# Two more projections ahead of the first attention step, and the first q pack on a second DMA queue

## The diff under test

FIRST grows by k1 and q1, and the slot list of batch 0 becomes that of the other batches, in which slot 0 is k2 and slots 1 to 3 are output projections of a batch before (none for batch 0). SyncE issues the packs of k1 and q1 ahead of the spill of x1. The pack of q0 is issued by GpSimd, with its quarters in another order and a semaphore of its own; what waited for the count of all q packs now waits for that semaphore and a count lower by one pack.

```diff
-FIRST = (("v", 0), ("v", 1), ("k", 0), ("q", 0), ("v", 2), ("v", 3))
-FIRST_SLOTS = [("k", 1, 0), ("q", 1, 0), ("k", 2, 0)] + SLOTS[3:]
+FIRST = (("v", 0), ("v", 1), ("k", 0), ("q", 0), ("v", 2), ("v", 3), ("k", 1), ("q", 1))
...
+        packed_q0 = sem("packed_q0")
...
             pack("k", 0, 0)
-            pack("q", 0, 0)
+            pack("k", 0, 1)
+            pack("q", 0, 1)
             spill_x1(0)
...
             for t in range(NT):
                 layer_norm_rstd(0, 0, t, y_mv, y_eps, y_rstd)
+            for half, split, parts in ((0, stage_hi["q"], (1, 0)), (1, stage_lo["q"], (3, 2))):
+                pool.wait_ge(split, 1)
+                for part in parts:
+                    pool.dma_start(f32(qp[part * HD:(part + 1) * HD, 0, :, :]).rearrange("p j n -> p (j n)"),
+                                   f32(stage["q"][half][:, :])).then_inc(packed_q0, 16)
...
                 if t == 0 and heads[0] == 0:
-                    for m in "kq":
-                        pe.wait_ge(packed[m], 64 * (NT * b + g + 1))
+                    pe.wait_ge(packed["k"], 64 * (NT * b + g + 1))
+                    pe.wait_ge(packed_q0, 64)
+                    need(pe, packed["q"], 64 * (NT * b + g))
...
-                    need(act, packed[kind], 64 * (NT * b + i))
+                    if kind == "k":
+                        need(act, packed["k"], 64 * (NT * b + i))
+                    elif NT * b + i > 0:
+                        act.wait_ge(packed_q0, 64)
+                        need(act, packed["q"], 64 * (NT * b + i - 1))
                     copy(stage[kind][0][:, :], ps[:, :]).then_inc(stage_hi[kind], 1)
```

More of the change, by code:

```diff
@@ L62 @@
 ACT_COPIES_3 = (1, 4, 5, 6)
-def slot_of(b, s):
-    return (FIRST_SLOTS if b == 0 else SLOTS)[s]
 def act_copies(b, s):
@@ L341, in is_live @@
         def is_live(slot, first, last):
-            rel = (FIRST_SLOTS if first else SLOTS)[slot][2]
+            rel = SLOTS[slot][2]
             return not (rel < 0 and first) and not (rel > 0 and last)
@@ L434, in batch @@
                 for s in range(STEPS):
-                    kind, i, rel = slot_of(b, s)
+                    kind, i, rel = SLOTS[s]
                     if s >= 12 and not last:
@@ L1327, in batch @@
                     if s > 0:
-                        (kind, i, rel), there = slot_of(b, s - 1), is_live(s - 1, first, last)
+                        (kind, i, rel), there = SLOTS[s - 1], is_live(s - 1, first, last)
                     else:
```

## What the kernel has to compute

```python
# 16 batches, N = 512 nodes, H = 512, 4 experts, 16 heads of 32
def layer0(x, adj):                       # expert chosen per batch from the mean of x
    W = expert_w[argmax(x.mean(1) @ router_w + router_b)]
    out = adj @ (x @ W)
    y = (out - mean_e) * rsqrt(var_e + 1e-5) * gamma_e + beta_e   # statistics over an expert's batches
    return relu(y)
def layer1(x, adj):                       # bias = adj + adj
    q, k, v = heads(x @ Wq.T), heads(x @ Wk.T), heads(x @ Wv.T)
    p = softmax(q @ k.T * H**-0.5 + 2 * adj)   # all-zero rows give 0
    return merge(p @ v) @ Wo.T
x = layernorm(x + layer0(x, adj))
x = layernorm(x + layer1(x, adj))
```

## The kernel as it stood

| what | value |
|---|---|
| median of 3 runs | 2211.37 us |
| profiled execution, its own time | 2215.36 us |
| its span | 2213.5 us |
| TensorE busy (PE) | 2121.2 us, 96% |
| VectorE busy (DVE) | 1591.0 us, 72% |
| ScalarE busy (ACT) | 1564.9 us, 71% |
| GpSimd busy (POOL) | 302.1 us, 14% |
| chain that ended last: PE / ACT / DVE / DMA | 74% / 7% / 7% / 1% |

### One profiled run, no edit

The page is one execution under the profiler, slowest core; times in us unless marked ns, Lnnn a source line. Parts: engine busy times, 40 slices in busy tenths (PEclk is TensorE's granted clock), DMA queues, the critical chain, the costliest instruction groups (busy, mean ns, idle before and its releaser), DMA issues.

```text
span 2213.5 us, 42478 instructions
## 1 busy us (share of the span) xinstructions
PE 2121.2 (96%) x14627; PEld 1689.7 (76%) x14627; DVE 1591.0 (72%) x4047; ACT 1564.9 (71%) x3501; POOL 302.1 (14%) x660
## 2 busy tenths in 40 slices
PE   6999999689999999999999999999999999999996
PEld 5778887467777777777777777777777777777774
DVE  5887878356767676767676767676767676868675
ACT  3544443277878787878787878787878787878784
POOL 0000000110202020202020202020202020202011
PEclk9999999799999999999999999999999999999999
DMA  6444343477777777777777877777778777777761
GB/s 224 159 161 159 119 165 135 98 103 129 137 133 136 134 135 133 137 133 137 132 137 132 138 133 139 129 140 132 136 129 140 136 134 134 135 135 134 132 101 45
DMA packets 149008, 297.18 MB, mean 134 GB/s; under 512 B 14514, under 2 KB 14546, under 8 KB 148690
## 3 DMA queue, kind: packets, MB, share of 16 engines
q1 hardware_dynamic: 137490, 256.97, 62.1%
q0 software_dynamic: 11328, 37.76, 6.1%
HBM read 110.12 MB, written 50.33 MB: 72 GB/s over the span
## 4 chain that ended last, share of the span: by engine, by line
PE 74%; ACT 7%; DVE 7%; issue 3%; DMA 1%; SPq 0%; POOL 0%; DVEq 0%; ACTq 0%; POOLq 0%
PE bank L637 26%; PE bank L683 17%; PE bank L667 11%; PE bank L652 9%; PE bank L574 5%; PE bank L557 5%; ACT prob L908 4%; DVE prob L1246 2%; ACT probT L810 2%; DVE z L1211 1%; PE bank L675 1%; PE bank L609 1%; DVE st_ln L1204 1%; DMA qp<-stage_q 1%; ACT v L882 1%
## 5 line engine op out<-in xcount | busy, mean ns | idle before, releaser
L1246 DVE CUSTOM_DVE_ANT_0 prob<-bank,adj_sb 128x512 f32<-128x512 f32 x1024 | 658.0, 686 | 156.8 <-PE bank L652 155.0
L908 ACT ACTIVATE prob<-prob,neg_max 128x512 f32<-128x512 f32 x1024 | 731.6, 724 | 20.2 <-DVE neg_max L1255 15.9
L810 ACT ACTIVATE probT<-bank 128x512 f32<-128x512 f32 x824 | 455.4, 594 | 323.3 <-PE bank L683 320.9
L683 PE MATMUL bank<-ident,prob 128*128 128x128 f32 x4096 | 544.1, 275 | 8.2 <-ACT probT L810 8.2
L683 PEld LDWEIGHTS bank<-ident,prob 128*128 128x128 f32 x4096 | 467.3, 141 | 109.1 <-issue 46.1
L652 PE MATMUL bank<-kp,qp 128*128 128x512 f32 x1024 | 349.4, 423 | 24.7 <-DMA qp<-stage_q 11.5
L1260 DVE COPY probT<-bank 128x512 f32<-128x512 f32 x200 | 136.4, 685 | 231.9 <-PE bank L683 231.9
L667 PE MATMUL bank<-probT,v 128*32 128x256 f32 x4096 | 247.6, 382 | 6.8 <-DVE probT L1260 6.8
L652 PEld LDWEIGHTS bank<-kp,qp 128*128 128x128 f32 x1024 | 177.4, 191 | 57.2 <-issue 21.4
L667 PEld LDWEIGHTS bank<-probT,v 128*32 128x32 f32 x4096 | 123.0, 109 | 107.5 <-issue 44.2
L908 ACT ACTIVATION_READ_ACCUMULATOR prob<-prob,neg_max 128x1 f32 x1024 | 204.8, 200 | 0.0
(11 more groups left out here) (124 smaller groups left out, 2092.6 us busy)
## 6 DMA issues: line engine op xcount, KB each, us to landing
kp<-stage_k SPq DMA_DIRECT2D x256, 256.0 KB, 6.8
qp<-stage_q SPq DMA_DIRECT2D x256, 256.0 KB, 8.4
x_raw<-in_x_dram SPq DMA_DIRECT2D x16, 1024.0 KB, 7.6
adj_raw<-in_adj_t_dram SPq DMA_DIRECT2D x16, 1024.0 KB, 9.7
outT_spill<-outT SPq DMA_DIRECT2D x16, 1024.0 KB, 5.2
v<-outT_spill SPq DMA_DIRECT2D x16, 1024.0 KB, 14.7
adj_sb<-in_adj_dram SPq DMA_DIRECT2D x64, 256.0 KB, 8.2
z<-in_x_dram POOLq DMA_DIRECT2D x64, 256.0 KB, 4.5
```

The source lines that it names most:

```text
L683: ins = nc.tensor.transpose(t_bank[j % 2][:, mt * P:(mt + 1) * P], prob[:, s % 2, j, mt * P:(mt + 1) * P], ident[:, :])
L810: return nc.scalar.activation(dst, src, ACT.Copy, scale=scale)
L908: nc.scalar.activation(prob[:, s % 2, j, :], prob[:, s % 2, j, :], ACT.Exp, scale=2.0, bias=neg_max[:, s % 2, j:j + 1], accum_out=row_sum[ ...
L1246: nc.vector.tensor_tensor_reduce(prob[:, s % 2, j, :], s_bank[j][:, :], adj_sb[:, t, :], 1.0, LOWEST, ALU.add, ALU.max, row_max[:, g % 2, ...
```

## Expected

Packing copies, not TensorE's work, were taken to bound layer 0's end to the first attention steps. Savings of 10.7 us (unchanged rate) and about 16.5 us (doubled), equally likely, were taken as 13.4 us: 2198 us, range 2193 to 2203.

## Measured

Run time stayed within half a per cent, down by 0.4%.

The changed kernel took 2202.86 us (median of 6 runs, 2201.74 to 2205.37) beside 2211.78 us for the kernel before in the same rounds: a ratio of 0.996, 95% interval 0.9947 to 0.9973, so 8.9 us (6.0 to 11.7) are gone.

What follows compares the result with a forecast made beforehand.

Steps and rivals of the forecast that it cites:

- What bounds the kernel there: From the end of layer 0 to the first attention steps, packing copies limit TensorE: idle 11.45 us, then 8.01 us.
- The sum at an unchanged copy rate: Group 1's scores come at about 453 us, after packs ending at about 448 us, against 463.68: 10.7 us saved.
- first scores at the time of before: Group 0's first attention scores were taken to start at 431.5 us if the copy rate is unchanged.
- start-up and step 0: From group 0's first scores, start-up and step 0 of attention were taken to last some 11 us.
- two steps without a projection: Attention steps 1 and 2 lose their projections and last 5.1 us each, before group 1's scores.
- twice the rate from two queues: Two queues writing different partition quarters double the pack rate: scores start at 425.7 us, gain about 16.5 us; equally likely.
- The evidence offered: Spill and load reached 407 GB/s just after the packs, offered as a sign that two queues may copy faster.
- The way to a slower kernel: Spill of x1 and load of batch 1 queue behind 2 MB of packs; relu stalls past 467 us: about 2215 us, chance 0.03.

## Review

### Why the prediction was right

**The main cause.** Attention in batch 0 ran into group 1 before the packed k1 and q1 had landed, and TensorE waited 8.01 us for them. Projecting the two ahead of the first scores let their 2 MB of packs follow those of group 0 without a pause, and that wait disappeared. Two runs show that this is the cause and not the place of the projections. With the projections moved but their packs held back to about where they were, the kernel took 2212.2 us, a ratio to the kernel before of 1.0001 (0.9991 to 1.0011). With the projections left in the steps and the wait for their packs taken away, by scoring that group from second packs of k0 and q0, it took 2202.29 us, 0.9958 (0.9944 to 0.9972). The change itself gave 0.996 (0.9947 to 0.9973).

**What bounds the kernel there.** The prediction held that the packs and not TensorE's work set the time from the end of layer 0 to the first attention steps. Right. In all runs whose packs of k1 and q1 came too late, group 1's first scores started when the q1 pack landed: 49.2 us after the first matmul of projection v2 in the kernel before, 44.0 and 48.3 us with packs held back by two lengths. With the packs early enough the chain of steps set it: 39.0 us. The trace of before put the 8.01 us down to "issue" and named no releaser, but the time from issue to landing of the q1 pack's last two copies names it:

```profile
DMA to landing us min/median/max: 10.4/10.7/10.9
```

The second of them was issued at 452.66 us and landed at 463.59; the scores began at 463.68. (The prediction counted 2 MB of packs from 444 to 464 us; at 128 GB/s it is 2.6 MB, and the other 0.5 MB is the first half of the k2 pack. Its sum doesn't use that.)

**The sum at an unchanged copy rate.** The prediction put group 1's scores 10.7 us earlier; the trace shows 10.19 us. Its terms: first scores at the time of before (measured 0.2 us later), 11 us of start-up and step 0 (10.8), and two steps without a projection at 5.1 us each (4.2 and 6.8, together 10.9 instead of 10.2). Of the 10.19 us, 9.8 last to the end of the trace, and the timed runs show 8.9 (6.0 to 11.7). By this sum alone the forecast would have been 2200.7 us; 2202.86 us was measured.

**The step that failed: twice the rate from two queues.** The prediction gave even odds to a doubled copy rate once the q0 pack went out from GpSimd's queue, worth 16.5 us instead of 10.7, and took about the middle (13.4 us; it is 13.6), 2198 us. The time came out 4.9 us above that, 0.1 us inside the range's upper end of 2203: that it lies in the range at all is luck. The rate stayed at 121 to 132 GB/s after the first 2 us, and with the q0 pack back on SyncE's queue the kernel took 2203.79 us, 0.996 (0.9946 to 0.9974). The evidence offered, 407 GB/s during the spill and the load, was of copies between SBUF and DRAM; the packs copy SBUF to SBUF, and no row of before had shown that kind faster than 131 GB/s past its first 2 us (186 GB/s). The two queues never moved packs at the same time for long enough to see a rate, so whether packs to different quarters can run faster side by side stays open. The 16 engines had room to move more while a pack ran: where the q0 pack ran beside the spill of x1, in the run with the k1 and q1 packs held back, its queue moved 0.26 MB in 2 us, as much as a pack alone, and the spill another 0.13 MB (rows in the last section). Whether the limit is the quarter of the partitions that each copy writes, these runs don't tell.

The Trainium skill's page "DMA: Bandwidth & Descriptors", section "Issuing engines are not separate DMA queues", says that copies started by different engines run on the same 16 DMA engines and interleave there, and that starting them from several saves only the time to issue them. On the rate the trace agrees: 128 GB/s at 414 to 416 us, all from SyncE's queue, and 125 GB/s at 422 to 424 us, all from GpSimd's. On the interleaving it agrees for a pack and the spill, and shows none between two packs. By that page the even odds should not have been given.

**The way to a slower kernel.** It was feared that the spill of x1 and the load of batch 1, now behind 2 MB of packs, would stall ScalarE's relu. The load went out 17 us later relative to the first matmul of v2 and landed at 453.11 us, and ScalarE waited 0.6 us. The relu comes only after three steps of attention, so there was just enough time. With spill and load put back ahead of the packs, and q0 on SyncE's queue, the kernel took 2203.18 us, 0.9954 (0.9938 to 0.9971), no different.

### What to carry to other kernels

Where work waits for a copy, look at when the copy could have started, and not only at what its consumer does meanwhile: filling an engine's idle time gains nothing while the same copy ends the wait, as the run with early projections and late packs shows (10.26 us of wait instead of 8.01). A pause in the DMA rate ahead of a wait for DMA, here 6 us at zero between the load of batch 1 and the k1 pack, was the sign that the producer came too late. A rate seen for one kind of copy is no evidence for another: spill and load reached 407 GB/s, the packs 121 to 132 from one queue or two.

### What the hardware showed unexpectedly

Two queues with packs pending were not served in turn in the middle of either queue's copies: in the changed kernel SyncE's queue had moved all 0.26 MB of 414 to 416 us and GpSimd's all 0.25 MB of 422 to 424 us, though SyncE's next packs had been issued from 420.21 us on. A pack and the spill of x1 were served in turn. In the run with the k1 and q1 packs held back until two steps' scores were done, GpSimd's pack of q0 (on the DMA queue that is also called q0) and SyncE's spill (on queue q1) moved, from 424 to 426 us (packets, MB, share of 16 engines' time):

```profile
q0 software_dynamic: 79, 0.26, 83.6%
q1 hardware_dynamic: 80, 0.13, 18.1%
```

That is 195 GB/s, with the pack as fast as when alone. Why two packs did not alternate as a pack and the spill did is not shown.

TensorE's granted clock stayed low well into the work after an idle time. After 11.4 us of idle time the kernel before had a mean of 0.64 in the 11.1 us from its first scores on, between the levels of 1.2 GHz (0.5) and 2.4 GHz (1.0), and six projection matmuls took 2.76 us instead of 1.55. After 6.2 us the changed kernel had 0.67 in 10.8 us. How long the idle time was made no difference that the traces show: 11.7 and 11.8 us, in the two runs with second packs of k0 and q0, gave 0.65 and 0.67, and 6.3 and 5.9 us, in the two with the q0 pack back on SyncE's queue, gave 0.60 and 0.64.
